# Turns of h behind the first three self products, two turns of x1 inside the right projection

### Which function is being tuned?

```python
def layer(h, params):
    u = jnp.einsum('bid,bjd->bij', h, h) / temper
    a = jax.nn.softmax(u, axis=-1)
    delta = a * adjacency_matrix
    attn = delta / (jnp.sum(delta, axis=-1, keepdims=True) + 1e-10)
    hl = h @ wl.T + b_l
    hs = h @ ws.T + b_s
    hr = h @ wr.T + b_r
    diag_a = jnp.diagonal(attn, axis1=1, axis2=2)
    ctx = einsum('bij,bjd->bid', attn * upper, hl) + diag_a[..., None] * hs + einsum('bij,bjd->bid', attn * lower, hr)
    o = (ctx - mean) / jnp.sqrt(var + LN_EPS) * g + beta
    return (jax.nn.relu(o), None)
...
x = x + gnn(layernorm(x), adj, ...)      # two layers
x = x + ffn(layernorm(x), ...)           # encoder, argmax of 8 experts, gelu(x w1 + b1) w2 + b2
```

### What was edited?

The three turns of h for the unit after next stand behind the first, second and third self product of the next unit, one behind each, instead of ahead of all nine. The first two turns of x1 stand ahead of the second and the third chunk of the right projection, instead of behind it; their wait stands ahead of the second chunk. The waits for h stand ahead of the self products. The last turn of x1 and the turn of delta stay.

```diff
--- before.py
+++ after.py
@@ -418,7 +418,7 @@
 
                 @block.tensor
                 def _(pe):
-                    def turn_h(v, n):
+                    def wait_h(v, n):
                         s, l, key = v
                         if l == 0:
                             pe.wait_ge(h0_ready, s + 1)
@@ -426,21 +426,30 @@
                             pe.wait_ge(tail_done, place(s, 0) + 1)
                         if later(n):
                             pe.wait_ge(hThi_ready, n)
-                        rows = h0 if l == 0 else h1[key % 2]
+
+                    def turn_h_chunk(v, c):
+                        rows = h0 if v[1] == 0 else h1[v[2] % 2]
+                        chunk = pe.transpose(hT_bank[:, c * P:(c + 1) * P], rows[:, c * P:(c + 1) * P], ident[:])
+                        if c == C - 1:
+                            chunk.then_inc(hT_done, 1)
+
+                    def turn_h(v, n):
+                        wait_h(v, n)
                         for c in range(C):
-                            last = pe.transpose(hT_bank[:, c * P:(c + 1) * P], rows[:, c * P:(c + 1) * P], ident[:])
-                        last.then_inc(hT_done, 1)
-
-                    def project(o, l, m, k):
+                            turn_h_chunk(v, c)
+
+                    def project(o, l, m, k, between=None):
 
                         for c in range(C):
+                            if between and c > 0:
+                                between(c)
                             hi, lo = own_hi[:, l, c, SLOT[k]], own_lo[:, l, c, SLOT[k]]
                             pe.matmul(o, hi, w_hi(l, m, c), start=False, stop=False, skip_group_check=True)
                             pe.matmul(o, hi, w_lo(l, m, c), start=False, stop=False, skip_group_check=True)
                             last = pe.matmul(o, lo, w_hi(l, m, c), start=False, stop=(c == C - 1), skip_group_check=True)
                         return last
 
-                    def own_products(u, n, k):
+                    def own_products(u, n, k, turned_next=None):
 
                         l = u[1]
                         pe.wait_ge(hThi_ready, n + 1)
@@ -450,17 +459,23 @@
                             hi, lo = own_hi[:, l, c, SLOT[k]], own_lo[:, l, c, SLOT[k]]
                             own_w_hi, own_w_lo = own_hi[:, l, c, WINDOW[k]], own_lo[:, l, c, WINDOW[k]]
                             pe.matmul(own_bank[:], hi, own_w_hi, start=False, stop=False, skip_group_check=True)
+                            if turned_next and c == 0:
+                                turn_h_chunk(turned_next, 0)
                             pe.matmul(own_bank[:], hi, own_w_lo, start=False, stop=False, skip_group_check=True)
+                            if turned_next and c == 0:
+                                turn_h_chunk(turned_next, 1)
                             last = pe.matmul(own_bank[:], lo, own_w_hi, start=False, stop=(c == C - 1), skip_group_check=True)
+                            if turned_next and c == 0:
+                                turn_h_chunk(turned_next, 2)
                         last.then_inc(own_done, 1)
 
                     def project_left(u, n, k):
                         pe.wait_ge(leftseed_ready, n + 1)
                         project(left_bank[:, 0:D], u[1], 0, k).then_inc(left_done, 1)
 
-                    def project_right(u, n, k):
+                    def project_right(u, n, k, between=None):
                         pe.wait_ge(rightseed_ready, n + 1)
-                        project(right_bank[:, 0:D], u[1], 2, k).then_inc(right_done, 1)
+                        project(right_bank[:, 0:D], u[1], 2, k, between).then_inc(right_done, 1)
 
                     def turn_delta(n):
                         pe.wait_ge(delta_ready, n + 1)
@@ -489,13 +504,14 @@
                         pe.matmul(o, down_lo, right_hi[:], start=False, stop=True, skip_group_check=True
                                   ).then_inc(ctx_done, 1)
 
-                    def turn_x1_first(s, k, n):
+                    def wait_x1(s, k, n):
                         pe.wait_ge(x1_ready, s + 1)
                         pe.wait_ge(deltaTlo_ready, n)
                         if later(s):
                             pe.wait_ge(x1T_copied, s)
-                        for c in range(2):
-                            pe.transpose(turned_bank[:, (2 + c) * P:(3 + c) * P], rows[:, k, c * P:(c + 1) * P], ident[:])
+
+                    def turn_x1_chunk(s, k, c):
+                        pe.transpose(turned_bank[:, (2 + c) * P:(3 + c) * P], rows[:, k, c * P:(c + 1) * P], ident[:])
 
                     def turn_x1_last(s, k, n):
                         pe.wait_ge(hThi_ready, n)
@@ -614,11 +630,17 @@
                     def step(i, key):
                         for half, u, _, v, t in slots(i, key):
                             n = passed(i)
+                            turning = half == 1 and sample(i, key, TURN_LAG)
                             if u:
                                 n, odd = number(u, half)
                                 project_left(u, n, odd)
-                                project_right(u, n, odd)
-                            turning = half == 1 and sample(i, key, TURN_LAG)
+
+                                def x1_chunk(c, turning=turning, n=n):
+                                    if c == 1:
+                                        wait_x1(*turning, n)
+                                    turn_x1_chunk(turning[0], turning[1], c - 1)
+
+                                project_right(u, n, odd, x1_chunk if turning else None)
                             routed = half == 0 and sample(i, key, LOGIT_LAG)
                             counted = half == 1 and batch_end(i, key, PLACE_LAG)
                             scored = half == 1 and batch_end(i, key, LOGIT_LAG)
@@ -626,9 +648,10 @@
                                 pe.wait_ge(x1T_copied, routed[0] + 1)
                                 if routed[1] % BATCH == BATCH - 1:
                                     logits(*routed, n + 2 if t else UNITS)
-                            if turning:
-                                turn_x1_first(*turning, n)
                             if turning and not u:
+                                wait_x1(*turning, n)
+                                for c in range(2):
+                                    turn_x1_chunk(turning[0], turning[1], c)
                                 turn_x1_last(*turning, UNITS)
                             if counted:
                                 places(*counted, n, u)
@@ -638,9 +661,12 @@
                                 turn_delta(n)
                             if turning and u:
                                 turn_x1_last(*turning, n + 2 if t else UNITS)
-                            if t:
+                            if t and v:
+                                wait_h(t, n + 2)
+                                own_products(v, n + 1, 1 - odd, t)
+                            elif t:
                                 turn_h(t, n + 2)
-                            if v:
+                            elif v:
                                 own_products(v, n + 1, 1 - odd)
                             if u:
                                 aggregate(n, odd)
```

### Where does the old version spend its time?

One profiled execution on the slowest core, in us unless ns is written; L12 is line 12 of the kernel. 1 busy time (PEld: TensorE's weight loads), 2 busy tenths in 40 slices (PEclk: granted clock), 3 DMA queues, 4 the chain that ended last, 5 costly groups with the idle time before them and its releaser, 6 DMA issues. The chain is left out here.

```text
span 2077.7 us, 48080 instructions
## 1 busy us (share of the span) xinstructions
PE 2020.2 (97%) x11971; PEld 1869.0 (90%) x11971; DVE 1690.2 (81%) x5270; ACT 1465.5 (71%) x3800; POOL 1393.7 (67%) x3270
## 2 busy tenths in 40 slices
PE   7999999999999999999999999999999999959997
PEld 6988889999999999999999999999999999848996
DVE  5788888888888888888888888888888888758997
ACT  5777777777777777777777777776777777637775
POOL 3566666666666676666666666667676666655776
PEclk9999999999999999999999999999999999979999
DMA  7101111211111111111111111111111111127995
GB/s 201 30 30 52 39 49 47 105 60 48 44 52 52 44 52 52 43 48 52 47 41 52 48 43 52 52 43 52 52 43 49 52 48 40 35 73 251 280 297 192
DMA packets 92549, 153.01 MB, mean 74 GB/s; under 512 B 17477, under 2 KB 68427, under 8 KB 92274
## 3 DMA queue, kind: packets, MB, share of 16 engines
q1 hardware_dynamic: 74292, 99.22, 16.5%
q0 software_dynamic: 17280, 50.62, 6.4%
q10 hardware_dynamic: 704, 0.10, 0.0%
HBM read 95.71 MB, written 56.92 MB: 73 GB/s over the span
## 5 line engine op out<-in xcount | busy, mean ns | idle before, releaser
L438 PE MATMUL bank<-wT_hi,own_hi 128*128 128x384 f32 x1536 | 513.3, 334 | 2.5 <-ACT bank L682 2.5
L440 PE MATMUL bank<-wT_hi,own_lo 128*128 128x384 f32 x1536 | 514.0, 335 | 0.0
L439 PE MATMUL bank<-wT_lo,own_hi 128*128 128x384 f32 x1536 | 513.1, 334 | 0.0
L452 PE MATMUL bank<-own_hi 128*128 128x512 f32 x768 | 324.2, 422 | 4.8 <-ACT bank L696 4.3
L454 PE MATMUL bank<-own_hi,own_lo 128*128 128x512 f32 x768 | 302.7, 394 | 0.0
L453 PE MATMUL bank<-own_lo,own_hi 128*128 128x512 f32 x768 | 300.2, 391 | 0.0
L438 PEld LDWEIGHTS bank<-wT_hi,own_hi 128*128 128x128 f32 x1536 | 288.4, 188 | 3.0 <-issue 1.9
L440 PEld LDWEIGHTS bank<-wT_hi,own_lo 128*128 128x128 f32 x1536 | 288.4, 188 | 0.0
L439 PEld LDWEIGHTS bank<-wT_lo,own_hi 128*128 128x128 f32 x1536 | 288.3, 188 | 0.0
L705 ACT ACTIVATE bank<-bank,sum_own 128x384 f32<-128x384 f32 x256 | 141.4, 552 | 208.1 <-issue 178.5
L1232 POOL TENSOR_TENSOR own_lo<-hT,own_hi 128x384 fp32r<-128x384 f32 x256 | 260.6, 1018 | 16.1 <-ACT own_hi L748 15.6
(11 more groups left out here) (217 smaller groups left out, 5551.6 us busy)
## 6 DMA issues: line engine op xcount, KB each, us to landing
stage<-buckets SPq DMA_DIRECT2D x71, 388.0 KB, 4.5
x_in<-in_x_dram SPq DMA_DIRECT2D x128, 192.0 KB, 2.6
x_res<-in_x_dram SPq DMA_DIRECT2D x128, 192.0 KB
adj_in<-in_adj_dram SPq DMA_DIRECT2D x128, 64.0 KB, 2.6
buckets<-pads SPq DMA_DIRECT2D x9, 388.0 KB, 4.9
out_dram<-out_rows,row_ids POOLq DMA_INDIRECT x142
buckets<-rows,dest_words POOLq DMA_INDIRECT x128, 2.7
w_top<-in_L_ffn_w_dram SPq DMA_DIRECT2D x2, 768.0 KB
```

What stands on the lines that cost most here:

```text
L438: pe.matmul(o, hi, w_hi(l, m, c), start=False, stop=False, skip_group_check=True)
L439: pe.matmul(o, hi, w_lo(l, m, c), start=False, stop=False, skip_group_check=True)
L440: last = pe.matmul(o, lo, w_hi(l, m, c), start=False, stop=(c == C - 1), skip_group_check=True)
L452: pe.matmul(own_bank[:], hi, own_w_hi, start=False, stop=False, skip_group_check=True)
```

### What were the times without the change?

| | before |
|---|---|
| time, median of 3 runs | 2076.92 us (2076.26 to 2077.11) |
| profiled execution, time | 2079.43 us |
| profiled execution, span | 2077.7 us |
| TensorE (PE) busy | 2020.2 us, 97% |
| VectorE (DVE) busy | 1690.2 us, 81% |
| ScalarE (ACT) busy | 1465.5 us, 71% |
| GpSimd (POOL) busy | 1393.7 us, 67% |
| granted TensorE clock | 0.99 |

### What was predicted before the run?

The prediction took TensorE to bound the graph stage. It summed 2076.9 us before, 0 for the moved turns and 1 us for late seeds to about 2078 us, with a range of 2062 to 2092 us.

### Did it help?

The edit hardly moved the run time (+0.38%).

The changed kernel takes 2084.84 us (median of 6 runs, 2083.62 to 2086.32) against 2077.02 us before (6 runs, 2076.26 to 2077.91): a ratio of 1.0038, 95% interval 1.0026 to 1.0050. It is slower by 7.8 us (5.4 to 10.4). The profiled execution took 2083.62 us, its span is 2081.9 us; that of before took 2079.43 us, above all six of its timed runs, so the two spans differ by 4.2 us only.

What follows compares the result with a forecast made beforehand.

Steps and rivals of the forecast that it cites:

- TensorE bounds the stage, and nothing else counts until it reaches TensorE: Graph stage: TensorE busy for 1675.1 of 1680.0 us, so a saving must shorten its own slots; other engines' waits cost nothing.
- A lone turn between products should again cost 0.11 us: 1024 turns times zero is zero: Eight moved turns in each of about 128 pairs: each costs 0.11 us as in a row, adding 0 us.
- the successor's load: TensorE's turns: each seems to cost what loading the next instruction takes, 0.11 us, whether a turn or a product follows.
- no change: Whole kernel: likeliest case, 2078 us; chance 0.42 of a time within 0.2%.
- The copy of hT is 0.58 us later, the self products want their seed 0.33 us sooner, the seed slips by 0.1 us and just arrives, 1 us in all: ScalarE's copy and seed ahead of the self products: pairs with more VectorE work may be slightly late, 1 us in all.
- The way to slower: Self products: seed 0.1 us late in every pair, 128 x 0.1 = 13 us, 2090 us; chance of slower 0.33.
- The way to faster: Moved turns: each hides half its 0.11 us under long neighbours, some 50 us saved, 2026 us; chance of faster 0.25.

### Why the time lay above the forecast, and what of it held

The kernel became slower because TensorE, which bounds the graph stage, takes longer for the same instructions in the new order. Over 96 of the 128 pairs of units (a pair is one unit of each half) a pair went from 14058.6 to 14096.2 ns at a granted clock of 1.00. TensorE's idle waits were 1.0 us before and 1.5 us after in 1500 us, and late loads of the first self product and of the first aggregation matmul together made about 9 ns a pair in both kernels. In what follows a turn is one 128-column transpose on TensorE, of h, of x1 or of delta. Two runs split this: with the turns of h alone moved a pair grew by 22.3 ns and the kernel by 4.3 us (ratio 1.0021, 1.0012 to 1.0030), with the turns of x1 alone moved by 14.9 ns and 2.1 us (1.0009, 1.0000 to 1.0018). Together that is 37.2 ns of the 37.6. With TensorE's order as it was before, and only ScalarE told later of the turned h, a pair took 14058.0 ns.

- **TensorE bounds the stage, and nothing else counts until it reaches TensorE: right.** Where TensorE's order was that of before and only ScalarE was told of the turned h three products late, the kernel took 2077.94 us against 2077.82 us.
- **"A lone turn between products should again cost 0.11 us: 1024 turns times zero is zero": this step failed, by a few ns a turn.** Moving the turns was put at nothing because a turn seemed to cost its successor's load wherever it stands; each pair, with its eight moved turns, took 37.6 ns more. It was right that no turn hides under its long neighbours: a turn and a product in alternation took 344 ns in the self products, where they took 340 in rows, and with eight turns of x1 alternating with products of the right projection 287 ns against 282. The 0.11 us itself held in the rows of the kernel before, 109 ns a turn. The Trainium skill, in "TensorE: Matmul & The Clock Gate", section "LDWEIGHTS (loading the stationary operand)", has a load of P columns at P / 1.2 ns, which is 107 ns for 128. The trace agrees if the load sets the spacing of turns in a row, 109 ns; a single load of a turn is recorded with 0.14 us. What the rule of "the successor's load" left out is that the rows were read to 0.01 us, and with 1024 turns an error of 4 ns is 4 us, the whole of the 0.2% within which "no change" was forecast. The sum had a term of zero where it should have had an interval.
- **The copy of hT is 0.58 us later, the self products want their seed 0.33 us sooner, the seed slips by 0.1 us and just arrives, 1 us in all: the shifts were right, the slip and the room were not.** Over 192 units the copy of hT came 0.67 us later, but the seed only 0.02 us, and its end lay 1.08 us ahead of the load that needs it before and 0.77 us after. The pass that was read had 0.46 us of room, less than half of the average. Some units were late even so: the first self product lost 7.0 ns a pair to a late seed, 0.9 us in 128 pairs if all are like these, close to the 1 us that was counted. This was partly luck, as the first aggregation matmul gained 7.3 ns a pair (8.9 ns of late loads before, 1.6 after), which the forecast did not have. The way to slower that was named, a seed 0.1 us late in every pair and 2090 us, did not happen, although the kernel did get slower.
- **The way to faster, half of a turn hidden and 2026 us: refuted** by the 344 and 287 ns above.
- **The range, 2062 to 2092 us, held the time**, 2084.84 us, but the likeliest case was "no change" at 2078 us.

What stays open. There is no single price per place where a turn follows a product. The change has 10 such places a pair where the kernel before had 2, and 37.6 ns make 4.7 ns for each added one; the turns of x1 moved alone add two at 7.5 ns; the turns of h moved alone add six at 3.7 ns; the turns of h in one row behind the third product add only two, yet a pair grew by 28.7 ns and the kernel took 3.9 us more (1.0018, 1.0009 to 1.0027), of which 25 ns lay in self products of 232.2 instead of 230.8 ns each (12 ns more in the turns and 12 ns less in the rest make up for each other). Eight turns of x1 in alternation cost 39 ns a pair where they stood and the pair grew by 18 only. So the order on TensorE, with the waits for h and x1 that moved along with the turns, is shown to be the cause, and that turns of h must not be alone is not. The moved waits and the moved turns were not told apart, and whether the later copy of hT adds anything in the new order was not tried; why a self product takes 225 ns on average in one place of an order and 235 in another wasn't found. Nor is the whole of the time accounted for: from unit 32 to unit 240 the change adds 4.0 us, of 7.8 (5.4 to 10.4) that were timed. In the first 250 us the three kernels with h moved waited 16 us in all for h and for the seed of the self products, the three with h in its old place 12 to 13 us. But the time from the start to unit 32 goes with the granted clock from 30 to 40 us: at 1.00 it was 264.1 us with h in its old place and 264.4 with h moved, at 0.83 it was 265.8 and 265.6, at 0.66 it was 266.0 before and 266.6 after. At the same clock the change costs the start 0.6 us at most, and the remaining 3 us or so stay open.

### What carries over to other kernels?

Here, where TensorE hardly waited, moving short matmuls between long ones hid nothing and cost 2 to 8 ns for each added place where they stood alone, and 14 ns for each where three stood in a row. Before a forecast of "zero times a thousand", divide the bound of interest by the count (4 us / 1024 = 4 ns) and ask whether the rows can tell that much. And a part of a change that looks dangerous, here the later signal to ScalarE, is tested by one run that gives the signal late and leaves the order alone. And room read from one pass (0.46 us for the seed) should be read over many (1.08 us on average).

### What did the runs show of the hardware?

- The stage repeats to a nanosecond a pair: 1349.63 and 1349.57 us over 96 pairs for two programs with the same order on TensorE, while whole executions of one kernel spread over 2.4 and 4.1 us (2076.91 to 2079.33 us and 2075.47 to 2079.53 us, 21 runs each). The spans of these two executions differ by 3.2 us, all of it outside of that stretch: 1.9 us ahead of unit 32, where one had a granted clock of 0.66 from 30 to 40 us and the other 1.00, and 1.2 us behind unit 240. So differences of 0.1% are better read between two such marks than from the span.
- A weight load for a turn that stands behind a single product is issued 0.13 to 0.14 us after the load ahead of it (1008.82 to 1008.96), where in a row it is 0.11 us, and the load after it comes 0.21 us later where the product takes 0.23: the product seems shorter and the turn longer, and only their sum, 344 ns, says what they cost.
- VectorE's product with the diagonal takes 0.29 us where GpSimd's own_lo is not running as it starts (39 of 213 times before, from 250 to 1750 us). Where it is, the product ends 0.15 us behind the end of own_lo, whenever it began (median 146 ns before, 147 after; 174 and 174 times). In the pass shown above own_lo ended at 1011.39 and the product, begun at 1010.49, at 1011.53:

```profile
1010.37 1.02 POOL L1232 TENSOR_TENSOR own_lo<-hT,own_hi 128x384 fp32r<-128x384 f32 x1
```

  So its mean moves with GpSimd's start: 756 ns before and with x1 alone moved, 728 ns with the change, 720 with h moved in a row, 700 with h alone moved and 697 with ScalarE only told late of hT. The last of these took the same time as the kernel before, so this is off the path that sets the time here.
